# Streamed attention: values, dots and turned rows at other steps of a section

### Which function is being tuned?

```python
Q = x @ W_q + b_q
K = x @ W_k + b_k
V = x @ W_v + b_v
scores = einsum('bhqd,bhkd->bhqk', Qh, Kh)
idx = clip(k - q, -2, 2) + 2
scores = (scores + einsum('bhqd,qkd->bhqk', Qh, rel_k_table[idx])) / sqrt(8)
scores = where(causal, scores, -1e9)
attn = softmax(scores, axis=-1)
out = einsum('bhqk,bhkd->bhqd', attn, Vh)
out = out + einsum('bhqk,qkd->bhqd', attn, rel_v_table[idx])
return out @ W_o + b_o
...
x = _layernorm(x + _L0_attn_ref(x, ...), axis=-1)
x = _layernorm(x + _L0_ffn_ref(x, ...), axis=-1)
x = _layernorm(x + _L1_attn_ref(x, ...), axis=-1)
```

### What was edited?

Three jobs move within the period of two sections; none is added or left out, and the code of each job is unchanged. The values of a group go from step 0 of an even section to its step 3, on TensorE and VectorE alike. The dots (first attention alone) go from step 0 of an even section to its step 1. The turn of a normed group and its store go from step 0 of an even section to step 3 of the odd section ahead of it. The order of jobs within a step, and so that of `values_out` ahead of `shifts` and `attended` on VectorE, is as before.

```diff
-    turn_at = {((out_section(g) + 1, 0) if g < groups - 1 else (out_section(g), 3)): g for g in range(groups)}
+    turn_at = {(out_section(g), 3): g for g in range(groups)}
...
-    values_of = lambda n, step: n // 2 if step == 0 and n % 2 == 0 and n < SEQS else None
+    values_of = lambda n, step: n // 2 if step == 3 and n % 2 == 0 and n < SEQS else None
...
-        if rel and step == 0 and n % 2 == 0 and n < SEQS:
+        if rel and step == 1 and n % 2 == 0 and n < SEQS:
             misc.append(("dots", n // 2))
...
-                    if rel and step == 0 and n % 2 == 0 and n < SEQS:
+                    if rel and step == 1 and n % 2 == 0 and n < SEQS:
                         near_dots(n // 2)
...
-                    if rel and step == 0 and n % 2 == 0 and n < SEQS:
+                    if rel and step == 1 and n % 2 == 0 and n < SEQS:
                         dots_copy(n // 2)
```

### Where does the old version spend its time?

The page is one execution under the profiler, slowest core; times in us unless marked ns, Lnnn a source line. Parts: engine busy times, 40 slices in busy tenths (PEclk is TensorE's granted clock), DMA queues, the critical chain, the costliest instruction groups (busy, mean ns, idle before and its releaser), DMA issues. The chain is left out here.

```text
span 2373.6 us, 50075 instructions
## 1 busy us (share of the span) xinstructions
PE 2061.2 (87%) x20550; PEld 1642.7 (69%) x20550; DVE 1429.3 (60%) x3461; ACT 815.3 (34%) x1312; POOL 730.0 (31%) x939
## 2 busy tenths in 40 slices
PE   5888887899997999997999968887788887679998
PEld 3656665788885777776888866765566665448887
DVE  4556654555555445445777766736999999543443
ACT  1333333322221333333222212232344444355553
POOL 1444445101111222215655543322444444200000
PEclk7999989899998999997999988887799998879999
DMA  3000000000001000001011000000000000000000
GB/s 118 2 2 2 2 2 2 1 1 1 1 1 54 2 2 2 2 2 54 19 36 35 20 31 19 1 1 1 1 2 2 2 2 2 2 1 5 10 10 14
DMA packets 16994, 27.71 MB, mean 12 GB/s; under 512 B 3057, under 2 KB 12796, under 8 KB 15743
## 3 DMA queue, kind: packets, MB, share of 16 engines
q1 hardware_dynamic: 16766, 24.51, 3.2%
HBM read 22.41 MB, written 2.10 MB: 10 GB/s over the span
## 5 line engine op out<-in xcount | busy, mean ns | idle before, releaser
L1038 DVE TENSOR_REDUCE a_smax<-bank 128x2 f32<-128x320 f32 (+2 forms) x512 | 232.4, 517 | 188.8 <-PE bank L776 188.7
L427 DVE TENSOR_TENSOR m_hid<-m_silu,bank 128x512 f32<-128x512 f32 x256 | 175.7, 687 | 225.6 <-PE bank L256 167.0
L322 ACT ACTIVATE m_silu<-bank 128x512 f32<-128x512 f32 x256 | 153.1, 598 | 446.7 <-PE bank L256 446.7
L265 PEld LDWEIGHTS bank<-wide,m_hid 128*128 128x128 f32 x2048 | 268.0, 193 | 25.7 <-DVE m_hid L427 6.9
L265 PE MATMUL bank<-wide,m_hid 128*128 128x128 f32 x2048 | 273.5, 277 | 5.6 <-DVE m_hid L427 5.6
L935 ACT ACTIVATE a_prob<-bank 128x768 f32<-128x768 f32 (+1 forms) x256 | 179.8, 754 | 273.2 <-PE bank L811 273.1
L254 PE MATMUL bank<-m_x_hi,m_w_hi 128*128 128x512 f32 x512 | 225.9, 441 | 1.1 <-DVE m_w_lo L409 1.1
L256 PE MATMUL bank<-m_x_hi,m_w_lo 128*128 128x512 f32 x512 | 204.1, 399 | 0.0
L255 PE MATMUL bank<-m_x_lo,m_w_hi 128*128 128x512 f32 x512 | 202.6, 396 | 0.0
L1261 POOL TENSOR_TENSOR a_corner<-a_corner,a_csum 128x1024 f32<-128x1024 f32 x64 | 123.6, 1932 | 235.3 <-DVE a_csum L1670 235.3
L805 PE MATMUL bank<-a_qf,a_kz 32*128 32x160 f32 (+2 forms) x2048 | 130.7, 344 | 34.0 <-DVE a_smax L1038 28.6
(11 more groups left out here) (402 smaller groups left out, 4401.4 us busy)
## 6 DMA issues: line engine op xcount, KB each, us to landing
wide<-in_m_w SPq DMA_DIRECT2D x6, 1024.0 KB, 6.8
fold_wst<-in_f_up SPq DMA_DIRECT2D x9, 512.0 KB, 4.0
fold_wst<-in_f_down SPq DMA_DIRECT2D x9, 512.0 KB, 4.9
x_tok<-in_x SPq DMA_DIRECT2D x4, 512.0 KB, 6.1
wide<-in_f_h SPq DMA_DIRECT2D x2, 1024.0 KB, 7.5
out<-x_tok SPq DMA_DIRECT2D x8, 256.0 KB, 2.3
wide<-in_f_w SPq DMA_DIRECT2D x3, 256.0 KB, 2.9
w_l_wqkv<-in_l_wqkv SPq DMA_DIRECT2D x2, 192.0 KB
```

The lines of the kernel that those rows point to most:

```text
L265: last = pe.matmul(bank[:, DOWN + nth % 2, t * P:(t + 1) * P], hid[:, k % 2, t * P:(t + 1) * P], w2[:, f, :], start=(f % FT == 0 and t == ...
L322: act.activation(silu[:, k % 2, :], bank[:, UP1 + k % 2, :], ACT.Silu).then_inc(silu_done, 1)
L427: dve.tensor_tensor(hid[:, k % 2, :], silu[:, k % 2, :], bank[:, UP3 + k % 2, :], ALU.mult).then_inc(hid_done, 1)
L1038: last = dve.tensor_reduce(smax[:, s, qt, h:h + 5:4], bank[:, b:b + 2, c:c + keys], AX_X, ALU.max)
```

### What were the times without the change?

| | |
|---|---|
| median of 3 runs | 2375.91 us (2372.58 to 2380.99) |
| profiled execution, its time and its span | 2375.37 us, span 2373.6 us |
| busy over the span: PE, DVE, ACT, POOL | 87%, 60%, 34%, 31% |
| first attention, 250 to 300 us: PE busy, granted clock | 41.84 of 50 us, 0.92 |
| the same, 50 to 100 us | 41.88 of 50 us, 0.97 |
| second attention, 850 to 900 us: PE busy, granted clock | 47.69 of 50 us, 1.00 |
| second attention, 780 to 1060 us, PE idle ahead of the masks L756 | 11.2 us |
| second half of the masks of a step to the end of its key scores, from 193.07 us / from 203.47 us | 3.65 us / 5.49 us |

### What was predicted before the run?

TensorE's chain was taken to bound both attentions. From 2376 us, 13 us of net waits and 7 us of lower clock were added, cut a little for unseen slack: 2394 us, range 2378 to 2407.

### Faster or slower?

Slower: a run takes 1.3% more time than it did.

| | before | after |
|---|---|---|
| median | 2378.38 us (2372.58 to 2380.99, 4 runs) | 2407.76 us (2405.54 to 2414.17, 4 runs) |
| ratio to before, 95% interval | | 1.0129 [1.0103, 1.0154] |
| profiled execution, span | 2373.6 us | 2412.4 us |

What follows compares the result with a forecast made beforehand.

Steps and rivals of the forecast that it cites:

- The main cause, as predicted: First attention, even step 3: VectorE runs values_out, shifts and attended behind TensorE's values, 4.7 us before the next maxima start.
- 3.3 us on TensorE's path: First attention: next maxima start 4.7 us after the values end instead of 1.4 us; key scores wait the difference.
- The gains, 1.7 us for each two sections: First attention: 0.56 us exponential waits in even steps 1 and 3, 0.82 us dots wait, less 0.2 us in even step 0.
- The net of cost and gains: First attention: 1.6 us lost per two sections, eight times, 13 us.
- The step that failed: First attention: idle stretches may lower TensorE's clock, 1.8 us in half of the eight cases, 7 us.
- the half: Share of the eight first-attention cases in which the idle stretch was taken to lower the clock, at 1.8 us each.
- A second term: Second attention: no near values, TensorE's own masks cover VectorE, only 11.2 us idle to gain; no change counted.
- the turn brings nothing: Odd step 3 of the first attention gets the turn, but that takes a slot; nothing counted.
- The way to the other side: VectorE's late chain absorbed, exponential and dots waits vanish: 1.9 us times eight, 2361 us; faster by over 0.3% given 0.13.

### Why was the prediction right in direction and wrong in size?

The prediction was 2394 us, 2378 to 2407, slower with 0.74. The kernel became slower, by 29 us in place of 16, and at 2407.76 us it lies just past the upper end of the range.

- The main cause, as predicted: moving the values to even step 3 puts VectorE's values_out ahead of its shifts and attended rows, and all three behind TensorE's values, so that the row maxima of the next sequence come late and TensorE's key scores wait for them. (Values_out is VectorE's copy of the values out of their banks.) The wait measures 3.3 us, against 0.44 at the same place before. The number that shows the cause: with values_out alone put behind the other two on VectorE, and all else as changed, the kernel took 2376.83 us against 2377.16 us for the kernel before, so the whole loss of 29 us went.
- The prediction put 3.3 us on TensorE's path for each two sections, as a delay of the maxima on top of a wait that was there already. In the trace the maxima start 4.28 us after the values end (244.42 to 248.70 us), where 4.7 us had been reckoned, and the wait grew by 2.9 us. But it came in seven periods and not in eight, since the first has no attended rows yet: 19.6 us in all, where 26 us had been reckoned.
- The gains, 1.7 us for each two sections or 14 us in all, were the waits for exponentials in two steps and the wait of the dots. They fell by 7.2 and 4.7 us, 12 us. The net of cost and gains, reckoned at 13 us, came to 9.2 us of added idle time in the first attention, so these terms were sized about right, by two misses that partly cancel.
- The step that failed is the clock's: 1.8 us for a low stretch, in half of the eight periods, 7 us in all, and nothing at any other place. TensorE's busy time in the first attention grew by 21.7 us for the same matmuls, with the granted clock down from 0.91 to 0.86. Added up over windows of 0.5 us, the time at the low level went from 69 to 121 us; 52 us more of it cost 21.7 us, which is 0.42 us for each. A low stretch stands at every one of the seven new waits, 31 us in all, by that price about 13 us (an estimate) where 7 had been put. The price of one, 1.8 us, was right on the average; the half was a guess, and the kernel before already had five waits of 1.74 us with a low stretch behind each. The other 21 us, net, by that price about 9 us, stand where the prediction put nothing: 8 us more at the start of the attention, 10 more behind the dots, 6 more at its end, and 3 less at the old waits of 1.74 us. These are places and not causes: with values_out put last on VectorE the low time is 73 us in all, though its start is as low as that of the changed kernel. With a pure delay on VectorE in the kernel before, all jobs in place, 33.0 us of added idle time brought 25.3 us of added busy time: the clock's part follows from the wait and is three quarters as large.
- These are figures of the slowest run of the changed kernel. If its idle time is the same in every run, the difference of the medians, 29 us, holds about 19 us of slower matmuls in both attentions, an estimate, in place of 28; the 7 us of the prediction are too few by either.
- A second term failed too: the second attention was counted as unchanged and took 8.0 us more in the profiled execution, 6.5 of it as busy time. Its idle time grew by 1.5 us, so VectorE's lateness is indeed covered there by TensorE's masks. With values_out put last on VectorE the second attention still has 6.2 us more busy time than before, and with the values moved alone 6.5 us. With the whole change but the first group's values at their old step it has 2.9 us more. In the first 30 us of the second attention the granted clock was 0.79 before, 0.64 after and 0.75 with those values put back. So some of it is the start of the attention, where TensorE stays longer at the low clock without the dense values; that this is all of it is not shown.
- That the turn brings nothing was right: moved alone it gave a ratio of 0.9989 [0.9974, 1.0003]. The dots moved alone gave 0.9973 [0.9955, 0.9990], about 6 us faster.

The way to the other side, that VectorE's late chain would be absorbed and the kernel reach 2361 us, did not come about. Even with that chain shortened, by values_out put last, the median is level with that of the kernel before. In the profiled executions the first attention is then 6.2 us shorter than before and the second 3.4 us longer.

### What carries over to other kernels?

When a job moves between steps, its consumer on the other engine moves too, and everything behind that consumer in program order now waits for the job's end; look there for what the first engine needs next. Put the work that has its inputs already ahead of the copy that must wait: here shifts and attended rows ahead of values_out were worth about 30 us. Where TensorE already falls to its low clock now and then, a new recurring wait of three to five microseconds costs more than its length, because the low clock behind it stretches work that is otherwise unchanged; in the kernel with the pure delay it cost nearly 1.8 times its length.

### What did the runs show of the hardware?

- The clock's share: a delay on VectorE in the kernel before added 33.0 us of idle time in eight waits of 4.2 to 4.9 us, and this brought 25.3 us of slower matmuls (granted clock 0.91 to 0.85). In the changed kernel with values_out last on VectorE, waits of 1.1 to 1.3 us in that place brought almost none: the first attention kept 0.91 and 328.20 us of busy time, against 327.62 us before.
- Which waits have a low stretch at or behind them, counted in windows of 0.5 us: all eight of 4.2 to 4.9 us in the kernel with the delay, all seven of 3.3 us in the changed kernel and six of seven with the values moved alone, all five of 1.74 us before and four of five in the changed kernel, and none of the seven of 1.1 to 1.3 us. The stretches last 3.5 to 7.5 us, but for one of 21 us early in the kernel with the delay.
- Dense matmuls in the first step of a stage can count for its start. With 16 value matmuls of 128 columns there, TensorE had the full clock from 42 to 54 us, and without them it had 0.50, in two kernels that differ in nothing else (the changed kernel, and the same with the first group's values at their old step). The kernel before, which has them there too, had 0.86.
- The low clock does not come from waits alone: in the changed kernel the stretch from 233 to 236 us has a clock of 0.50 though TensorE is busy throughout (3.00 of 3.00 us). Ahead of it stand the dots, 16 matmuls with 16 columns each, and in the ten microseconds ahead no wait above 0.55 us. Between 90 and 430 us the clock fell 1.5 to 2.1 us behind the start of the dots at four of six places in the changed kernel and at two of six before. With the dots alone moved the first attention had 4.7 us more busy time. What sets the clock down there was not isolated.
